# Both batches as one operand of 512 columns in two recurrent steps, gates made by feature chunk

### Which function is being tuned?

```python
# x: (32, 256, 256), adj: (256, 256); in_mat = out_mat = adj
h = x
for _ in range(3):
    a_in = einsum('nm,bmd->bnd', adj, h);  a_out = einsum('nm,bmd->bnd', adj, h)
    av = concatenate([a_in, a_out], -1)
    z = sigmoid(av @ w3.T + b3 + h @ u3.T + bu3)
    r = sigmoid(av @ w4.T + b4 + h @ u3.T + bu3)
    hv = tanh(av @ w5.T + b5 + (r * h) @ u5.T + bu5)
    h = (1.0 - z) * h + z * hv
x = layernorm(x + h)
q, k, v = x @ Wq + bq, x @ Wk + bk, x @ Wv + bv            # 8 heads of 32
attn = softmax(q k^T / sqrt(32) + (1 - adj) * -1e9)
x = layernorm(x + (attn v) @ Wo + bo)
```

### Which lines change?

In steps 1 and 2 of lane 0 the moving operand is both batches together, 512 columns. A bank then holds one feature chunk of both batches rather than both chunks of one batch, and the last digit of `u`, `r`, `z`, `v`, `w`, `wl` (and of their tanh and elementwise work) is a chunk. `u` and `w` take one input chunk and go `across` both banks; the others finish one bank `alone`. The products a and the turn t stay by batch. All five orders are written anew.

```diff
+PAIRED = ((0, 1), (0, 2))
...
+        def piece(t, p, s, i):
+            return t[:, i, :] if paired(p, s) else of_batch(t, i)
...
+                def across(psums, weights, right, terms, of, start=False):
+
+                    for c in of:
+                        for t, (l, r) in enumerate(terms):
+                            for o in range(C):
+                                nc.tensor.matmul(psums[o][:], weights[l][:, c, o * P:(o + 1) * P], right[r][:, c, :],
+                                                 start=(start and c == 0 and t == 0), stop=False,
+                                                 skip_group_check=True)
+
+                def alone(psum, weights, right, o, terms, start=False):
+
+                    for t, (l, r) in enumerate(terms):
+                        for c in range(C):
+                            last = nc.tensor.matmul(psum[:], weights[l][:, c, o * P:(o + 1) * P], right[r][:, c, :],
+                                                    start=(start and c == 0 and t == 0), stop=False,
+                                                    skip_group_check=True)
+                    return last
...
+                HIGH, LOW = ((0, 0), (1, 0)), ((0, 1),)
+                banks, banks_beside = L.gate_bank[0:2], L.gate_bank[2:4]
+
+                if name == "u" and paired(p, s):
+                    pe.wait_ge(L.hT_hi_made, made_state(b))
+                    if b == 0:
+                        wait_ge(pe, L.z_tanh_made, every(s - 1))
+                    across(banks, weight("u3", s), hT, HIGH, (b,), start=True)
...
+                if name == "ul" and paired(p, s):
+                    pe.wait_ge(L.hT_lo_made, made_state(b))
+                    across(banks, w_s["u3"], hT, LOW, (b,))
...
+                if name == "r" and paired(p, s):
+                    pe.wait_ge(L.a_hi_made, every(s))
+                    alone(banks[b], weight("w4", s), aT, b, HIGH)
...
+                if name == "rl" and paired(p, s):
+                    pe.wait_ge(L.a_lo_made, every(s))
+                    alone(banks[b], w_s["w4"], aT, b, LOW).then_inc(L.r_prod, 1)
...
+                if name == "z" and paired(p, s):
+                    pe.wait_ge(L.r_tanh_made, one)
+                    alone(banks[b], weight("w3", s), aT, b, (*HIGH, *LOW)).then_inc(L.z_prod, 1)
...
+                if name == "v" and paired(p, s):
+                    pe.wait_ge(L.a_lo_made, every(s))
+                    alone(banks_beside[b], weight("w5", s), aT, b, (*HIGH, *LOW), start=True)
...
+                if name == "w" and paired(p, s):
+                    pe.wait_ge(L.rh_hi_made, one)
+                    across(banks_beside, weight("u5", s), rhT, HIGH, (b,))
...
+                if name == "wl" and paired(p, s):
+                    pe.wait_ge(L.rh_lo_made, every(s))
+                    alone(banks_beside[b], w_s["u5"], rhT, b, LOW).then_inc(L.v_prod, 1)
...
                 if name == "t":
 
-                    pe.wait_ge(L.move_made, one)
-                    pe.wait_ge(L.h_new, one)
+                    pe.wait_ge(L.move_made, after_batch(p, s, b))
+                    pe.wait_ge(L.h_new, after_batch(p, s, b))
...
+            def tanh_chunk(to, bank_of, c, bias, done, scale=1.0):
+                nc.scalar.activation(to, bank_of[:], ACT.Tanh, bias=bias[:, c:c + 1], scale=scale).then_inc(done, 1)
```

TensorE's order, from the first product of lane 0's step 1 to the first of attention (`x1:00`), before and after:

```diff
-    ... u:010 u:101 al:101 t:001
-    a:010 u:011 al:010 ul:010 a:011 r:010 rl:010 r:100 al:011 z:010 ul:101 ul:011 r:011 rl:011 v:010
-    w:010 wl:010 rl:100 z:011 v:011 w:011 wl:011 t:010 r:101 z:100 a:020 al:020 u:020 ul:020 r:020
-    rl:020 t:011 v:020 rl:101 u:021 a:021 al:021 z:020 w:020 ul:021 wl:020 r:021 rl:021 v:021 t:020
-    z:021 w:021 wl:021 v:100 w:100 wl:100 v:101 t:021 x1:00 w:101 z:101 wl:101 ...
+    ul:100 a:010 u:010 al:010 ul:101 a:011 al:011 u:011 r:011 ul:010 r:010 ul:011 rl:010 rl:011 r:100 rl:100
+    z:010 v:010 v:011 z:011 w:010 w:011 wl:010 wl:011 v:100 w:100 z:100 u:020 t:010 t:011 wl:100 r:101 a:020
+    al:020 rl:101 a:021 al:021 u:021 r:020 r:021 ul:020 t:100 ul:021 rl:020 v:020 rl:021 z:020 z:021 v:021
+    w:020 w:021 wl:020 wl:021 z:101 a:110 u:110 t:020 t:021 al:110 v:101 ul:110 w:101 r:110 x1:00 v:110
```

More of the change, by code:

```diff
@@ L52 @@
[L52 to L61, removed]
+    fill:5 fill:4 xt:0 u:000 ul:000 a:000 xt:1 al:000 a:001 u:001 r:000 al:001 ul:001 rl:000 r:001 rl:001
@@ new lines @@
+    x1:10 rl:110 k:00 wl:101 q:00 k:10 q:10 vv:00 vv:10 u:111 score:00 t:101 z:110 w:110 a:111 turn:00
+    turn:01 turn:02 turn:03 al:111 wl:110 mix:00 tri:00 ul:111 r:111 rl:111 score:01 t:110 v:111 z:111 a:120
+    al:120 turn:04 turn:05 turn:06 turn:07 u:120 mix:01 tri:01 o:00 w:111 wl:111 o:01 ul:120 ol:00 ol:01
+    r:120 rl:120 score:10 t:111 v:120 z:120 w:120 wl:120 a:121 al:121 turn:10 turn:11 turn:12 turn:13 t:120
+    u:121 mix:10 tri:10 ul:121 r:121 rl:121 score:11 x1:20 z:121 v:121 w:121 wl:121 k:20 turn:14 turn:15
@@ L62 @@
+    turn:16 turn:17 t:121 q:20 mix:11 tri:11 o:10 vv:20 x1:30 o:11 score:20 ol:10 k:30 q:30 ol:11 vv:30
+    turn:20 turn:21 turn:22 score:30 turn:23 tri:20 mix:20 turn:30 score:21 turn:31 turn:32 turn:33 tri:30
+    turn:24 mix:30 turn:25 score:31 turn:26 turn:27 tri:21 turn:34 o:20 mix:21 turn:35 turn:36 ol:20 turn:37
+    tri:31 ol:21 mix:31 o:30 ol:30 ol:31
 """)
 SCALAR_ORDER = in_order("""
-    load:u3
-    x_hi:000 xT_hi:000 hi:adjT x_hi:001 xT_hi:001 a_hi:000 hi:w4 a_hi:001 hi:w3 r_tanh:000 r_tanh:001
@@ L66 @@
[L66 to L80, removed]
@@ L81 @@
-    spread:30 exp2:25 exp:26 exp2:26 exp:27 exp2:27 copy:24 copy:26 exp:34 exp2:34 exp:35 exp2:35
-    spread:21 exp:36 exp2:36 exp:37 exp2:37 copy:34 copy:36 spread:31
+    load:u3 xT_hi:000 x_hi:000 hi:adjT x_hi:001 xT_hi:001 a_hi:000 hi:w4 a_hi:001 hi:w3 r_tanh:000 x_hi:100
+    hi:w5 hi:u5 x_hi:101 r_tanh:001 z_tanh:000 xT_hi:100 rh_hi:000 rh_hi:001 z_tanh:001 cand:000 cand:001
+    xT_hi:101 hT_hi:000 h_hi:000 h_hi:001 hT_hi:001 a_hi:100 a_hi:010 a_hi:011 r_tanh:010 rh_hi:010
+    r_tanh:100 hi:wq a_hi:101 z_tanh:010 r_tanh:011 rh_hi:011 hi:wk z_tanh:011 rh_hi:100 cand:010 cand:011
@@ new lines @@
+    hT_hi:010 h_hi:010 h_hi:011 cand:100 z_tanh:100 hT_hi:011 hi:wv a_hi:020 hi:wo a_hi:021 hT_hi:100
+    h_hi:100 r_tanh:020 rh_hi:020 r_tanh:021 r_tanh:101 z_tanh:020 rh_hi:021 z_tanh:021 rh_hi:101 cand:020
+    cand:021 a_hi:110 x1T_hi:00 x1T_hi:10 r_tanh:110 z_tanh:101 k_hi:00 cand:101 rh_hi:110 q_hi:00 k_hi:10
+    q_hi:10 hT_hi:101 exp:00 h_hi:101 exp2:00 exp:01 exp2:01 exp:02 exp2:02 exp:03 exp2:03 copy:00 copy:02
+    a_hi:111 cand:110 z_tanh:110 spread:00 oT_hi:00 r_tanh:111 hT_hi:110 h_hi:110 exp:04 exp2:04 exp:05
@@ new lines @@
+    exp2:05 exp:06 exp2:06 exp:07 rh_hi:111 exp2:07 copy:04 copy:06 copy:07 z_tanh:111 a_hi:120 spread:01
+    oT_hi:01 cand:111 r_tanh:120 exp:10 rh_hi:120 exp2:10 exp:11 h_hi:111 exp2:11 exp:12 z_tanh:120 cand:120
+    exp2:12 exp:13 exp2:13 hT_hi:111 copy:10 copy:12 a_hi:121 spread:10 r_tanh:121 exp:14 x1T_hi:20 exp2:14
+    exp:15 rh_hi:121 exp2:15 z_tanh:121 exp:16 exp2:16 cand:121 oT_hi:10 exp:17 exp2:17 k_hi:20 copy:14
+    copy:16 copy:17 q_hi:20 spread:11 oT_hi:11 x1T_hi:30 exp:20 exp2:20 exp:21 k_hi:30 exp2:21 q_hi:30
@@ L83 @@
+    exp:22 exp2:22 copy:20 exp:23 exp2:23 copy:21 exp:30 copy:23 exp2:30 spread:20 exp:31 exp2:31 exp:32
+    exp2:32 exp:33 exp2:33 exp:24 exp2:24 copy:32 exp:25 spread:30 exp2:25 exp:26 exp2:26 exp:27 exp2:27
+    copy:24 exp:34 exp2:34 copy:26 exp:35 spread:21 exp2:35 exp:36 exp2:36 exp:37 exp2:37 copy:34 copy:36
+    spread:31
 """)
 VECTOR_ORDER = in_order("""
-    make:blank make:power hi:u3 lo:u3 xT_lo:000 x_lo:000 lo:adjT x_lo:001 sum:w4 xT_lo:001 a_lo:000
-    lo:w4 sum:w3 make:bias a_lo:001 lo:w3 sum:w5 xT_full:000 lo:w5 rh:000 x_lo:100 lo:u5 xT_full:001
@@ L87 @@
[L87 to L110, removed]
+    make:blank hi:u3 lo:u3 xT_lo:000 x_lo:000 lo:adjT xT_full:000 x_lo:001 sum:w4 xT_lo:001 a_lo:000 lo:w4
+    sum:w3 make:bias a_lo:001 lo:w3 sum:w5 rh:000 lo:w5 x_lo:100 lo:u5 x_lo:101 xT_full:001 keep:000 rh:001
@@ new lines @@
+    rh_lo:000 xT_lo:100 keep:001 rh_lo:001 m:000 h_new:000 m:001 h_new:001 h_lo:000 h_lo:001 xT_lo:101
+    hT_lo:000 hT_lo:001 a_lo:010 a_lo:011 a_lo:100 rh:010 rh_lo:010 rh:011 rh:100 rh_lo:011 keep:010
+    keep:011 m:010 h_new:010 rh_lo:100 m:011 h_new:011 lo:wq a_lo:101 hT_lo:010 h_lo:010 lo:wk h_lo:011
+    keep:100 m:100 hT_lo:011 lo:wv a_lo:020 a_lo:021 h_new:100 make:power hT_lo:100 rh:020 lo:wo h_lo:100
+    rh:021 rh:101 rh_lo:020 keep:020 rh_lo:021 make:mask keep:021 m:020 h_new:020 m:021 h_new:021 y1:020
@@ new lines @@
+    stats1:020 y1:021 moments1:020 var1:020 stats1:021 moments1:021 norm1:020 a_lo:110 var1:021 norm1:021
+    x1T_lo:00 rh_lo:101 x1T_lo:10 rh:110 m:101 keep:101 k_lo:00 q_lo:00 k_lo:10 h_new:101 v:00 q_lo:10 v:10
+    hT_lo:101 rh_lo:110 mask:00 mask2:00 mask:01 mask2:01 h_lo:101 mask:02 mask2:02 mask:03 mask2:03 copy:01
```

(91 more changed lines are left out.)

19 lines of the change are left out of this document (9 added, 10 removed).

### What does the profiler show before the change?

The page is one execution under the profiler, slowest core; times in us unless marked ns, Lnnn a source line. Parts: engine busy times, 40 slices in busy tenths (PEclk is TensorE's granted clock), DMA queues, the critical chain, the costliest instruction groups (busy, mean ns, idle before and its releaser), DMA issues.

```text
span 182.1 us, 4240 instructions; the slowest of 8 cores (181.5 to 182.1 us)
## 1 busy us (share of the span) xinstructions
PE 173.5 (95%) x1607; PEld 162.5 (89%) x1607; DVE 140.8 (77%) x381; ACT 115.4 (63%) x308; POOL 17.1 (9%) x30
## 2 busy tenths in 40 slices
PE   7999999999999999999999999999999999989980
PEld 7899999999999999999999899899979979666750
DVE  2487969445647589788786768689989999998994
ACT  2366757345735865339339669859558958899910
POOL 1000000000000000110000600000220010521232
PEclk9999999999999999999999999999999999999997
DMA  5696000831000000000000000000000000000012
GB/s 152 210 302 205 0 0 4 203 116 32 2 0 0 4 0 4 0 0 4 0 0 4 0 2 4 2 0 4 29 29 4 2 0 4 29 4 2 31 49 70
DMA packets 4820, 6.83 MB, mean 38 GB/s; under 512 B 576, under 2 KB 3392, under 8 KB 4800
## 3 DMA queue, kind: packets, MB, share of 16 engines
q1 hardware_dynamic: 4656, 6.30, 11.5%
q10 hardware_dynamic: 144, 0.26, 0.4%
HBM read 5.51 MB, written 1.05 MB: 36 GB/s over the span
## 4 chain that ended last, share of the span: by engine, by line
PE 88%; DMA 4%; DVE 4%; issue 1%; SPq 1%; POOL 0%; POOLq 0%; DVEq 0%
PE gate_bank L410 64%; PE gate_bank L611 7%; DMA x<-x 4%; PE gate_bank L636 4%; PE gate_bank L600 4%; PE gate_bank L527 3%; PE gate_bank L658 1%; PE gate_bank L545 1%; PE gate_bank L647 1%; PE gate_bank L620 1%; DVE r_tanh L1014 1%; PE gate_bank L663 1%; DVE hT L317 1%; DVE z_tanh L1014 1%; DVE spare_b L317 0%
## 5 line engine op out<-in xcount | busy, mean ns | idle before, releaser
L410 PE MATMUL gate_bank<-aT_parts,w_hi 128*128 128x256 f32 x288 | 50.6, 284 | 0.0
L410 PEld LDWEIGHTS gate_bank<-aT_parts,w_hi 128*128 128x128 f32 x288 | 40.7, 189 | 0.2
L410 PE MATMUL gate_bank<-aT_parts,w_lo 128*128 128x256 f32 x144 | 28.4, 280 | 0.0
L410 PEld LDWEIGHTS gate_bank<-aT_parts,w_lo 128*128 128x128 f32 x144 | 22.0, 189 | 0.0
L789 ACT ACTIVATE r_tanh<-r_tanh,stat 128x256 f32<-128x256 f32 x32 | 16.0, 501 | 5.1 <-DVE stat L1014 5.1
L712 ACT ACTIVATE r_tanh<-gate_bank,bias_r 128x256 f32<-128x256 f32 x24 | 10.1, 473 | 12.4 <-PE gate_bank L410 12.4
L410 PE MATMUL gate_bank<-rhT_parts,u_hi 128*128 128x256 f32 x96 | 17.5, 284 | 0.0
L789 ACT ACTIVATE z_tanh<-z_tanh,stat 128x256 f32<-128x256 f32 x32 | 15.9, 503 | 0.0
L1014 DVE CUSTOM_DVE_ANT_0 r_tanh<-gate_bank,mask 128x256 f32<-128x256 f32 x32 | 12.2, 417 | 2.8 <-PE gate_bank L600 2.7
L410 PEld LDWEIGHTS gate_bank<-rhT_parts,u_hi 128*128 128x128 f32 x96 | 13.8, 189 | 0.0
L712 ACT ACTIVATE gate_bank<-gate_bank,bias_v 128x256 f32<-128x256 f32 x24 | 9.7, 445 | 6.4 <-PE gate_bank L410 6.2
(11 more groups left out here) (154 smaller groups left out, 454.7 us busy)
## 6 DMA issues: line engine op xcount, KB each, us to landing
x<-x SPq DMA_DIRECT2D x4, 256.0 KB, 8.5
out<-x SPq DMA_DIRECT2D x8, 128.0 KB, 1.7
spare_a<-w4T SPq DMA_DIRECT2D x1, 512.0 KB, 7.5
spare_b<-w3T SPq DMA_DIRECT2D x1, 512.0 KB, 8.7
spare_a<-w5T SPq DMA_DIRECT2D x1, 512.0 KB, 9.7
...
```

The source lines that it names most:

```text
L410: last = nc.tensor.matmul(psum, left_at(left[l], c), right_at(right[r], c), start=(start and n == 0), stop=(stop and n == wanted[-1]), ski ...
```

### How fast was the old version?

| | before |
|---|---|
| time, median of 3 (lowest to highest) | 184.78 us (184.25 to 187.13) |
| the profiled execution's own time | 183.85 us |
| its span, slowest core (all cores) | 182.1 us (181.5 to 182.1) |
| mean granted TensorE clock of the cores | 0.991 to 1.000 |
| PE busy | 173.5 us (95%), 1607 matmuls |
| VectorE (DVE) busy | 140.8 us (77%) |
| ScalarE (ACT) busy | 115.4 us (63%) |
| GpSimd (POOL) busy | 17.1 us (9%) |

### Faster or slower?

The kernel now needs 1.3% more time.

| | before | after |
|---|---|---|
| time, median of 6 (lowest to highest) | 184.56 us (184.25 to 187.13) | 187.05 us (186.73 to 187.34) |
| ratio, 95% interval | | 1.0131 [1.0102, 1.0159] |
| the profiled execution's own time | 183.85 us | 187.26 us |
| span of the cores | 181.5 to 182.1 us | 184.6 to 185.4 us |
| matmuls; PE busy | 1607; 173.5 us | 1487; 174.6 us |

The kernel became 1.3% slower, by 2.5 us. Ratios compare undisturbed executions alone; a median is of all executions, and the one experiment where that matters gives its undisturbed times too.

A forecast was written before the change was run, and what follows sets the result against it. The prediction took TensorE to bound the recurrent steps: 184.8 us, less 1.8 us for merged matmuls, plus 0.5 us of idle time at joins, gave 183.5 us, 8 times in 10 between 181.6 and 186.2 us.

The forecast's parts named there:

- That TensorE bounds the recurrent steps: In the recurrent steps: TensorE is the limit, busy 12.00 of 12.00 us in both stretches read, with 88% of the last-ending chain.
- The saving per merged pair of matmuls: Lane 0, steps 1 and 2: 240 matmuls become 120, each merge saving about 12 ns or 24 ns, 1.4 to 2.9 us.
- The term of 1.8 us: The total gain taken for merging matmuls in lane 0, between the estimates 1.4 and 2.9 us, nearer the first.
- The joins: At r, z, v and wl, which now need both batches' operands: a little PE idle time, put at 0.5 us.
- the remade orders "may lose or win some tenths": The rewritten orders of the engines' work: a loss or gain of some tenths of a us, not in the sum.
- The strongest way to the other side: Some 64 lane 1 matmuls (7.6 us) ahead of attention start it late, leaving VectorE the limit at the end: about 187.5 us.
- ScalarE's saving: On ScalarE, off the path: 12 tanh pairs become single instructions, perhaps 0.3 us less each.

### Why was the prediction wrong?

The prediction was a gain of about 1.3 us, to 183.5 us, with a range up to 186.2 us; the kernel took 187.05 us, 2.5 us more than before. The main cause is the remade orders of the engines' work: with them alone, and no product of 512 columns, the kernel took 1.3% more than before, as much as with the whole change.

**That TensorE bounds the recurrent steps** held. It was busy 12.00 of 12.00 us in both windows read there (32 to 44 and 44 to 56 us), before and after.

**The saving per merged pair of matmuls, priced at 12 to 24 ns, was mis-sized.** I took what a matmul of 256 columns costs above 256 columns at 2.4 GHz, 119 less 107 ns, for a fixed cost of the instruction. It isn't: 28 matmuls of 512 columns took 6.52 us, 232.9 ns each, against 118.75 ns for 256. Nearly all the excess grows with the columns. The term of 1.8 us was 0.3 to 0.6 us. The Trainium skill, page "TensorE: Matmul & The Clock Gate", section "Back-to-back issue gap", puts the fixed part of an isolated matmul at about 2.5 ns; that is near the 3 to 5 ns found here. For 512 columns it gives about 216 ns isolated and about 131 ns in a stream of weight loads and matmuls; this trace has 233 ns in such a stream, and the measurement decides.

**The joins, the places where a product must wait for both batches, were priced at 0.5 us of idle time whatever the orders.** In the changed kernel hardly any of it shows (0.08 us from 68 to 80 us, none from 32 to 68 us), because work of the other lane fills them. Without that filling the price was too small by far. With the new products and the orders of before, TensorE waited 3.6 us for the layer norm ahead of attention and 1.8 us at the turns of the state, the granted clock fell to 0.50 for about 6 us on the core read, and the kernel took 4.0% more than before. With one step alone made by chunk it took 1.5% more. A product by feature chunk ends the stagger of the two batches: neither can be turned, split or normed until both are done.

**That the remade orders "may lose or win some tenths" is the step that failed, and it holds the main cause.** The orders avoid the joins' idle time by pulling work of the second pair of batches (lane 1) ahead of attention, and these orders cost 2.2 us by themselves: with all new orders and every product still by batch the kernel took 186.4 us against 184.24 us, a ratio of 1.0131, the same as that of the whole change. There, as after the change, attention started 6 to 7 us later and what followed got shorter by only 3.6 to 3.7 us, for 6.6 us of TensorE's work moved ahead. The products of 512 columns neither caused this loss nor paid for it; but without new orders they lost more.

**The strongest way to the other side, which I named with 187.5 us,** was the late start of attention, and the time came out within 0.5 us of it. That nearness is in part luck, as the 187.5 us were not added up from terms. I counted 64 matmuls moved ahead where it was 52 and 4 turns (6.6 us). Its first half, the late start with less work made up behind it, is what the traces show. Its second half, VectorE as the limit, isn't shown: VectorE's busy time from the end of the recurrent steps to the end of the kernel was the same (35.15 and 35.22 us), and it was the stretch around it that grew from 39.6 to 41.0 us; from 120 to 160 us VectorE was busy 36.2 us after the change against 38.1 us before. The time fell outside my range because I took the orders for interchangeable.

**ScalarE's saving** was off the path, as said, but smaller: a pair of tanh of 256 columns takes 0.84 us, a single one of 512 takes 0.69 us, so 0.15 us each and not 0.3. The rows are from before's timeline, then from after's groups by form.

```profile
69.94 0.84 ACT L712 ACTIVATE z_tanh<-gate_bank,bias_z 128x256 f32<-128x256 f32 x2 [0.88 <-PE gate_bank L410]
```

```profile
L783 ACT ACTIVATE z_tanh<-gate_bank,bias_z 128x512 f32<-128x512 f32 x4 | 2.8, 694 | 0.8 <-PE gate_bank L489 0.8
```

I had doubled the mean of a single instruction (about 470 ns), and two in a row overlap. The Trainium skill, page "ScalarE: Activation LUTs", section "What ACT_TABLE_LOAD costs", says that neighbours overlap by about 93 ns; 2 x 470 - 840 = 100 ns agrees.

**What stays open.** No single part of the remade orders was shown to hold the 2.2 us. Putting back the start of the program gave nothing that shows (ratio 1.0142 to the kernel before), putting back the sequence of the last stretch gave nothing (1.0176 and 1.0158), and putting back everything behind lane 0's step 2 made it worse (1.0303). With 3.3 or 6.5 us of lane 1's work moved ahead of attention in the kernel before, 1.9% and 4.4% were lost, in part in waits and in clock that the change doesn't lose. That attention's late start is the reason fits all of this; that it is the reason, or the whole of it, was argued and not shown. Whether yet another order would let the products of 512 columns keep their 0.3 to 0.6 us without the loss was not tried.
